# Shared experts' pieces dealt five to each routing, and all masks of the second attention made by GpSimd at the end of the expert stage

### What does this kernel compute?

```python
x = x + _L0_xattn_ref(ctx, ctx, _layernorm(x), mask_1x1xSxS2, ...)
# L0 FFN: shared experts plus the top 2 of 8 experts
shared_out = einsum(silu(einsum(x, shared_gate)) * einsum(x, shared_up), shared_down)
router_probs = softmax(einsum(x, router))
topk_probs, topk_idx = top_k(router_probs, 2)
expert_out = einsum(silu(gate) * up, experts_down)
x = x + routed + shared_out
# L1 attention: 4 batches, 16 heads, a mask of its own for each batch
scores = jnp.where(mask, -1e9, scores)
x = x + softmax(scores) @ v @ Wo.T + bo
x = x + _L1_ffn_ref(_layernorm(x), ...)   # quantised MLP
```

### What does the change do?

Each engine's order in the groups is rewritten. Before, routing `s + 1` ran with all six pieces of the shared experts of group `s`. Now the pieces are numbered through (`shared(n)`), four run in the opening, five with each of the seven further routings, and the last ten behind the last routing; piece order puts the next group's first `gate_up` between a group's two `down`s. A fourth set of high and low rows is kept, on the memory that the keys and values of the second attention take later. The table is made in three parts with pieces between them, and 8 filler matmul calls stand where 14 stood. The masks of all four batches are made by GpSimd behind its last scatter, on memory of the expert weights, with eight operations; VectorE's eight mask operations in the second attention are gone. ScalarE's order is rewritten in the same way and is not shown.

```diff
-ROWSETS, XSETS = 4, 3
+ROWSETS, XSETS = 4, 4
+PARTS, OPENING, STEADY = 6, 4, 5
...
-                if layer == 1 and t % TB == 0:
-                    dve.wait_ge(s_m, 2 * (t // TB) + 2)
...
-            def mask_of(b):
-
-                of = sb["mask"][:, batch(b), :]
-                dve.tensor_scalar(of, sb["m1"][:, batch(b), :], 0.0, None, ALU.is_equal).then_inc(s_m, 1)
-                dve.wait_ge(s_m, 2 * b + 1)
-                dve.tensor_scalar(of, of, HUGE, NEG, ALU.mult, ALU.add).then_inc(s_m, 1)
...
+            pool.wait_ge(q_down, NQ + 2)
+            for b in range(B):
+                part = slice(b * TB, (b + 1) * TB)
+                pool.tensor_scalar(sb["mask1"][:, part, :], sb["m1"][:, part, :], 0.0, None, ALU.is_equal).then_inc(s_mask, 1)
+            for b in range(B):
+                part = slice(b * TB, (b + 1) * TB)
+                pool.wait_ge(s_mask, b + 1)
+                pool.tensor_scalar(sb["mask1"][:, part, :], sb["mask1"][:, part, :], HUGE, NEG, ALU.mult, ALU.add)
...
-            def turn_ahead(s, j):
-                if s + 2 < NG:
-                    turn(s + 2, j)
-
-            def group(s):
-                turn_ahead(s, 0)
-                gate_up(s, 0, 0)
-                if s + 1 < NG:
-                    route_back(s + 1)
-                gate_up(s, 0, 1)
-                turn_ahead(s, 1)
-                gate_up(s, 1, 0)
-                turn_ahead(s, 2)
-                gate_up(s, 1, 1)
-                if s + 1 < NG:
-                    find(s + 1, s + 2 == NG)
-                down(s, 0)
-                turn_ahead(s, 3)
-                down(s, 1)
-                if s + 2 < NG:
-                    route(s + 2)
+            def shared(n):
+
+                s, k = divmod(n - 1, PARTS) if n else (-1, PARTS - 2)
+                if k == PARTS - 2:
+                    if s + 1 < NG:
+                        gate_up(s + 1, 0, 0)
+                elif k < 3:
+                    gate_up(s, (k + 1) // 2, (k + 1) % 2)
+                else:
+                    down(s, (k - 3) // 2)
+
+            def turn_ahead(r, j):
+                if r + 2 < NG:
+                    turn(r + 2, j)
+
+            def routing(r):
+                n = OPENING + STEADY * r
+                turn_ahead(r, 0)
+                shared(n)
+                route_back(r + 1)
+                shared(n + 1)
+                turn_ahead(r, 1)
+                shared(n + 2)
+                turn_ahead(r, 2)
+                shared(n + 3)
+                find(r + 1, r + 2 == NG)
+                turn_ahead(r, 3)
+                shared(n + 4)
+                if r + 2 < NG:
+                    route(r + 2)
 
             route(0)
             turn(1, 0)
             pe.wait_ge(sb["split_low"], PIECES)
-            gate_up(0, 0, 0)
+            shared(0)
             route_back(0)
             turn(1, 1)
-            gate_up(0, 0, 1)
+            shared(1)
             turn(1, 2)
+            shared(2)
             find(0)
             turn(1, 3)
+            shared(3)
             route(1)
-            turn(2, 0)
-            gate_up(0, 1, 0)
-            route_back(1)
-            turn(2, 1)
-            gate_up(0, 1, 1)
-            find(1)
-            turn(2, 2)
-            down(0, 0)
-            turn(2, 3)
-            down(0, 1)
-            route(2)
-            for s in range(1, NG):
-                group(s)
-            keep_busy(pe, sb, pX, 14)
+            for r in range(NG - 1):
+                routing(r)
+            for n in range(OPENING + STEADY * (NG - 1), PARTS * NG + 1):
+                shared(n)
+            keep_busy(pe, sb, pX, 8)
...
+            def routing(r):
+                n = OPENING + STEADY * r
+                low_ahead(r, 0)
+                compare(r + 1)
+                shared(n)
+                rank_of(r + 1)
+                choose(r + 1)
+                shared(n + 1)
+                low_ahead(r, 1)
+                shared(n + 2)
+                low_ahead(r, 2)
+                describe(r + 1)
+                shared(n + 3)
+                places(r + 1)
+                if r + 2 == NG:
+                    dve.tensor_tensor(behind[:], totals, base[:], ALU.add).then_inc(behind_ok, 1)
+                shares(r + 1)
+                addresses(r + 1)
+                low_ahead(r, 3)
+                shared(n + 4)
...
+            rest = OPENING + STEADY * (NG - 1)
+            table(0, [
                 lambda: dve.tensor_scalar(room[:], totals, HALF / 2 - 0.5, 1.0 / HALF, ALU.add, ALU.mult),
                 lambda: dve.tensor_scalar(room[:], room[:], MAGIC, None, ALU.add),
                 lambda: dve.tensor_scalar(room[:], room[:], -MAGIC, None, ALU.add),
                 lambda: dve.tensor_tensor_scan(ends[:], sb["ones"][:, 0:NE], room[:], 0.0, ALU.mult, ALU.add),
-                lambda: dve.tensor_tensor(starts[:], ends[:], room[:], ALU.subtract),
+                lambda: dve.tensor_tensor(starts[:], ends[:], room[:], ALU.subtract)])
+            shared(rest)
+            shared(rest + 1)
+            table(5, [
                 lambda: dve.tensor_tensor(later[:], per_half(nth[:]), per_expert(ends[:], NH), ALU.is_ge),
                 lambda: dve.tensor_reduce(owner[:], later[:], AX.X, ALU.add),
                 lambda: dve.tensor_scalar(owner[:], owner[:], float(NE - 1), None, ALU.min),
                 lambda: dve.tensor_tensor(oneh[:].rearrange("p (n e) -> p n e", e=NE), per_half(owner[:]),
-                                          per_expert(nth[:, 0:NE], NH), ALU.is_equal),
+                                          per_expert(nth[:, 0:NE], NH), ALU.is_equal)])
+            shared(rest + 2)
+            shared(rest + 3)
+            table(9, [
...
-                    sb["mask"] = own("mask1", [P, T, SK])
+                    sb["mask"] = sb["mask1"]
                     sb["w1"], sb["w2"] = own("w1", [P, G, HID]), own("w2", [P, KH, D])
                 attention_phase(nc, dram, sb, layer)
 
+        with ExitStack() as early:
+            for name in ("xh_fourth", "xl_fourth"):
+                sb[name] = early.enter_context(nc.sbuf_tensor(name, [P, G, GW], F32R))
         keep("K1", [P, B, G, HQ * SK])
         keep("V1", [P, B, G, CK, P // 2])
         sb["rep"] = [ctx.enter_context(nc.sbuf_tensor(f"rep{i}", [P, G * CK * P], F32)) for i in range(2)]
         sb["sx"] = [ctx.enter_context(nc.sbuf_tensor(f"sx{i}", [P, ST, ROW], F32)) for i in range(2)]
         sb["y_in"] = [ctx.enter_context(nc.semaphore(f"first_in{n}")) for n in range(3)]
         attention_weights(ctx, 1)
+        with ExitStack() as early:
+            sb["mask1"] = early.enter_context(nc.sbuf_tensor("mask1_early", [P, T, SK], F32))
         moe = ExitStack()
         sb["rt"] = moe.enter_context(nc.sbuf_tensor("rt", [P, G, NE], F32))
         sb["W"] = moe.enter_context(nc.sbuf_tensor("W", [P, CH, WC], F32R))
@@ -2309,6 +2307,7 @@
         sb["tag"] = "_f0"
         moe_phase(nc, dram, sb)
         moe.close()
+        keep("mask1_room", [P, T, SK])
```

More of the change, by code:

```diff
@@ L506, in attention_phase @@
         if layer == 1:
-            s_m, s_abs, s_tot, s_q, s_clip, y_in = (sem(n) for n in (
-                "first_step", "abs_sums", "abs_total", "quant_step", "clipped", "y_in"))
+            s_abs, s_tot, s_q, s_clip, y_in = (sem(n) for n in (
+                "abs_sums", "abs_total", "quant_step", "clipped", "y_in"))
             head_turned, head_copied, w_rounded = (sem(n) for n in ("head_turned", "head_copied", "w_rounded"))
@@ L1098, in step @@
                     split_router()
-                if layer == 1 and t == -4:
-                    mask_of(0)
                 if has(-1):
@@ L1120, in step @@
                     first_units(t)
-                if layer == 1 and -2 <= t < B - 3:
-                    mask_of(t + 3)
                 if has(2):
@@ L1176, in moe_phase @@
         zeros, behind = sbt("zeros", [P, ST // 2, ROW]), sbt("behind", [P, NE], mybir.dt.int32)
-        behind_ok, tail_zeroed = sem("behind_ok"), sem("tail_zeroed")
+        behind_ok, tail_zeroed, s_mask = sem("behind_ok"), sem("tail_zeroed"), sem("mask_step")
         base = sbt("base", [P, NE])
@@ L1189, in moe_phase @@
             own_set = lambda n, shape, d: groups.enter_context(nc.sbuf_tensor(n + tag, shape, d))
-            xh, xl = ([sb[n + "_first"], second, own_set(n + "_third", [P, G, GW], F32R)]
+            xh, xl = ([sb[n + "_first"], second, own_set(n + "_third", [P, G, GW], F32R), sb[n + "_fourth"]]
                       for n, second in (("xh", xh_second), ("xl", xl_second)))
@@ L1538, in high, with shared, norm_ahead, high_ahead @@
                 act.activation(hh[c][:], hf[c][:], ACT.Copy).then_inc(hh_ok, 1)
[L1540 to L1564, removed]
+            def shared(n):
+                s, k = divmod(n - 1, PARTS) if n else (0, PARTS)
+                if k in (0, 2):
+                    silu(s, k // 2)
+                if k in (1, 3):
+                    high(s, k // 2)
```

(82 more changed lines are left out.)

### What did one profiled run look like?

One profiled execution on the slowest core, in us unless ns is written; L12 is line 12 of the kernel. 1 busy time (PEld: TensorE's weight loads), 2 busy tenths in 40 slices (PEclk: granted clock), 3 DMA queues, 4 the chain that ended last, 5 costly groups with the idle time before them and its releaser, 6 DMA issues. The chain is left out here.

```text
span 861.6 us, 24135 instructions
## 1 busy us (share of the span) xinstructions
PE 782.1 (91%) x9200; PEld 650.6 (76%) x9215; DVE 713.7 (83%) x1406; ACT 626.2 (73%) x1168; POOL 575.5 (67%) x665
## 2 busy tenths in 40 slices
PE   9799999999689897899997699999999789999995
PEld 8688888888467676799997588888788545556563
DVE  5699998887767776688875898999899679999996
ACT  3688888887544523688852489888788589999995
POOL 2545878746065664177774998799988797777551
PEclk9999999999999999999999799999999999999997
DMA  7700111000022226467645766000303200005000
GB/s 235 165 3 3 51 52 39 3 3 2 1 87 83 91 79 223 123 216 223 212 137 165 272 98 100 3 3 3 51 3 50 38 7 26 31 25 86 32 25 30
DMA packets 49056, 66.34 MB, mean 77 GB/s; under 512 B 10096, under 2 KB 37360, under 8 KB 48944
## 3 DMA queue, kind: packets, MB, share of 16 engines
q1 hardware_dynamic: 32192, 36.69, 14.6%
q0 software_dynamic: 15136, 27.53, 12.6%
q10 hardware_dynamic: 1616, 0.58, 0.3%
HBM read 34.76 MB, written 25.84 MB: 70 GB/s over the span
## 5 line engine op out<-in xcount | busy, mean ns | idle before, releaser
L592 POOL TENSOR_TENSOR sm_a<-sm_a,mx_a 128x1232 f32<-128x1232 f32 x64 | 144.1, 2251 | 78.7 <-DVE mx_a L989 78.5
L1283 POOL DMA_INDIRECT mixed<-rep,qidx_f x78 | 76.5, 981 | 48.0 <-DVE rep L1894 25.4
L759 PE MATMUL pT_a<-ident,pr_a 128*128 128x128 f32 x640 | 92.9, 277 | 1.8 <-ACT pr_a L890 1.7
L989 DVE TENSOR_REDUCE mx_a<-sm_a 128x16 f32<-128x1232 f32 x64 | 91.8, 1435 | 2.0
L890 ACT ACTIVATE pr_a<-sm_a 128x1232 f32<-128x1232 f32 x64 | 79.1, 1235 | 16.8 <-POOL sm_a L592 16.8
L759 PEld LDWEIGHTS pT_a<-ident,pr_a 128*128 128x128 f32 x640 | 75.8, 144 | 3.7 <-ACT pr_a L890 2.8
L783 PE MATMUL pA_a<-aw,ot_a 128*128 128x256 f32 x256 | 66.2, 381 | 1.0 <-DVE x L1007 0.9
L2078 PE MATMUL pS<-b,dg 128*128 128x512 f32 x124 | 59.1, 599 | 4.1 <-PEq L470 4.1
L1277 POOL DMA_INDIRECT slots<-sx,idx_f x32 | 31.4, 982 | 37.9 <-DVE idx_f L1742 29.1
L900 ACT ACTIVATE V<-pT_a 128x512 f32<-128x512 f32 (+1 forms) x96 | 47.1, 529 | 9.5 <-PE pT_a L759 8.6
L774 PE MATMUL pO_a<-rep,V 128*32 128x128 f32 x1024 | 52.2, 276 | 1.4 <-DVE ot_a L1002 1.4
(11 more groups left out here) (378 smaller groups left out, 2599.7 us busy)
## 6 DMA issues: line engine op xcount, KB each, us to landing
sx<-slots SPq DMA_DIRECT2D x39, 272.0 KB
x<-x_in SPq DMA_DIRECT2D x4, 1024.0 KB, 9.2
x<-mixed POOLq DMA_DIRECT2D x4, 1024.0 KB, 9.5
out_x<-x SPq DMA_DIRECT2D x32, 128.0 KB, 1.7
rep<-gu_in SPq DMA_DIRECT2D x10, 256.0 KB, 3.3
slots<-zeros_f SPq DMA_DIRECT2D x9, 272.0 KB, 3.2
ha<-mixed SPq DMA_DIRECT2D x2, 1024.0 KB, 7.9
w<-w_in SPq DMA_DIRECT2D x2, 1024.0 KB, 12.2
```

The costliest lines, as they stand in the source:

```text
L592: pool.tensor_tensor(heads, heads, mx[u][:].rearrange("p (h a) -> p h a", a=1).broadcast_to([P, HEADS, SK]), ALU.subtract).then_inc(shifte ...
L759: mm = pe.transpose(pT[:, (J * t + j) % 2, (n % 4) * P:(n % 4 + 1) * P], pr[u][:, g, c * P:(c + 1) * P], sb["ident"][:])
L989: dve.tensor_reduce(mx[u][:], sm[u][:].rearrange("p (h k) -> p h k", k=SK), AX.X, ALU.max).then_inc(maxed, 1)
L1283: pool.indirect_dma_start(dram["mixed"][:], bass.IndirectOffsetOnAxis(qidx[:, at:at + 1], 0), ys[q % 2][:, j, :], None).then_inc(out_moved ...
```

### What were the times without the change?

| what | us |
|---|---|
| median of three runs | 864.79 |
| the profiled execution's own time | 863.36 |
| its span in the trace | 861.6 |
| TensorE (PE) busy | 782.1 (91%) |
| TensorE weight loads (PEld) busy | 650.6 (76%) |
| VectorE (DVE) busy | 713.7 (83%) |
| ScalarE (ACT) busy | 626.2 (73%) |
| GpSimd (POOL) busy | 575.5 (67%) |
| expert stage's groups, TensorE | from about 229 to 341.6 in the span |
| quads | from about 345 to 460 |
| second attention | begins at about 471 |

### What happened to the run time?

The kernel now needs 0.88% more time.

The change makes the kernel slower: 873.71 us (median of ten runs, 869.17 to 876.27) against 864.87 us. The ratio is 1.0088, with a 95% interval of 1.0064 to 1.0113. That is 8.8 us more, where 9 us less had been forecast.

The account below looks back on a forecast made before the run. It took TensorE's short waits in the expert stage's first part and GpSimd's idle time before the second attention as bounds: minus 9 to 10 us and plus 1 us, together minus 9, 856 us, range 849 to 862.

Parts of the forecast that it names:

- 13 us of masks: Second attention's head: eight mask operations moved from VectorE to GpSimd, at 1.63 us for 128x616, make 13 us.
- charged 3 us: Boundary after the expert stage: GpSimd idled only 9.96 us after its last scatter, so the next phase opens about 3 us later.
- The row that gave 1.63 us each: Profile row the forecast used to size the masks: a GpSimd operation of 128x616 took 1.63 us.
- the prediction's own rule: Opening of the second attention: 13 us of GpSimd masks set against 9.96 us of idle time, about 3 us later.
- the last scatter starts at least four pieces (5.6 us) sooner: End of expert routing: ten pieces behind the last routing instead of six; the 3.8 us before the transposes shrink by about 3.
- VectorE's tighter spacing: Expert stage's first part: tighter spacing for the same VectorE work, and the table cut in three, give 1 us back.
- the gain of 9 to 10 us in this stage: Expert stage's first part, routing and shared experts: sum of the forecast's terms there, minus 9 to 10 us.
- rows being there when TensorE is done: Before the first expert transposes: rows ready when TensorE ends, so the 3.8 us from 341.57 to 345.34 shrink by about 3.
- the wait on hl: TensorE before the down-projection matmuls: a piece of about 1.4 us covers most of it, taking 6 of 9.8 us.
- VectorE's relief: Second attention's head: eight mask operations leave VectorE, one of 1.65 us before the first masking; about 2 us leave that path.
- The way to the other side: Strongest contrary case: stage gives only 2 us, masks at 2 us each delay second attention by 7; near 870 us; slower 0.07.

### Why was the prediction wrong?

**Main cause: GpSimd's idle time was not free.** The prediction took the 9.96 us between GpSimd's last scatter and the next phase as room, set 13 us of masks against it, and charged 3 us. The time from the end of the scatter to the opening (SyncE's first load) grew by 9.8 us instead, from 9.5 to 19.3. At this boundary the next phase did not open sooner than about 9.1 us behind GpSimd's last operation in any kernel. Before, that delay ran beside loads and statistics that also start from the last scatter: GpSimd's scatter ended at 461.42, and VectorE's last operation at 470.64, 0.28 us ahead of the opening.

```profile
470.48 0.16 DVE L150 SCALAR_TENSOR_TENSOR nm<-mv,rs 128x2 f32<-128x2 f32 x1
...
470.92 0.99 SPq L576 DMA_DIRECT2D ha<-mixed  x2
```

So there was less than 0.4 us of room, and what ends GpSimd's part of the phase later pushes the opening by nearly as much. The phase opened 9.13 us behind GpSimd's last operation in the changed kernel (477.51 to 486.64) and with the masks alone (474.50 to 483.63), and 9.14 us behind it when a single memset of 0.1 us was put there, late, behind VectorE's statistics (472.46 to 481.60). With this memset and nothing else changed the kernel took 872.9 us against 863.3. With only the masks moved to GpSimd it took 872.6 us, and with the same masks made by ScalarE in the same gap 863.6 us against 864.5. So the main cause of the 8.8 us is shown: the masks end GpSimd's part of the phase 10.2 us behind its last scatter, and the opening follows.

What the 9.1 us are made of is not shown. In the order of the instructions only a branch stands there, and then the barrier of all engines. The Trainium skill, "Runtime: NRT & Kernel Launch", section "Instruction fetch mechanics", says that a taken branch whose target is outside the fetched window forces a fetch before the engine goes on. The traces show no such fetch here: of the packets of the instruction queues none starts in these 9.1 us in the changed kernel, with the masks alone or with the late memset (there none between 458.5 and 483.5).

**The size of the masks was overrated, and it did not help.** The eight operations took 10.1 us, not 13: 7.38 us for four from bytes and 2.71 us for four from floats. The row that gave 1.63 us each was of an operation on two tensors, and the masks read one. By the prediction's own rule (subtract the idle time) they would have cost 0.1 us, so it was the rule that brought the loss and not the size.

**The routings did not get shorter.** The prediction said that with ten pieces left behind the last routing instead of six, the last scatter starts at least four pieces (5.6 us) sooner, and that VectorE's tighter spacing costs 1 us. Both terms failed, and with them the gain of 9 to 10 us in this stage. Counted from the first router matmul, the last addresses came 3.4 us later (103.7 us against 100.3). With only the order of the pieces changed the kernel took 867.3 us, plus 3.9; of this the trace has 2.9 us in the stage (122.6 against 119.7) and 1.8 ahead of it. Five pieces with each routing instead of six took work off TensorE, but by the order of the programs a routing is a serial loop: router matmul, ScalarE's copy of the logits, turning back, VectorE's compare and rank, its low halves through one transposing bank, the next router matmul. In the stretch 253:321 after, five routings and a bit, TensorE was busy 54.57 of 68.00 us, where it had been busy 59.23 of 66.00. Between two routings stood 12.4 to 15.2 us after and mostly 13.2 before. When TensorE turned the logits back before the first piece of each routing, the last addresses came 2.8 us sooner than with the new order alone and the median fell by 1.5 us. That supports the loop as a cause and sizes a part of it. With VectorE's low halves moved ahead of the ranking the last addresses came 2.9 us later and the median was 6 us higher, so that step is not the one that paces the loop; which one does is not shown.

The worst routing after, on TensorE's timeline: the third transposes wait 2.31 us for the low half of the second, and the piece behind the wait runs at 0.63 us a matmul instead of 0.39.

```profile
299.91 0.40 PE L1212 MATMUL pGU_f<-xh_first,W 128*128 128x512 f32 x1
302.61 0.43 PE L1298 MATMUL pX_f<-ident,rows_third_f 128*128 128x128 f32 x2 [2.31 <-DVE xl_third_f L1666]
302.78 0.70 PE L1210 MATMUL pGU_f<-xh_first,W 128*128 128x512 f32 x1
303.27 0.63 PE L1211 MATMUL pGU_f<-xl_first,W 128*128 128x512 f32 x1
```

And VectorE in that time: all of this stands between the copy of the turned logits and the low half (the last line) that TensorE waits for.

```profile
297.33 0.19 DVE L1675 COPY lt_f<-pL_f 128x32 f32<-128x32 f32 x1 [0.74 <-PE pL_f L1312]
...
298.33 1.22 DVE L1757 TENSOR_TENSOR x<-pD_f,x 128x1024 f32<-128x1024 f32 x1
...
300.47 0.42 DVE L1693 TENSOR_REDUCE rank_f<-gt_f 128x32 f32<-128x256 f32 x1
...
301.45 0.68 DVE L1746 TENSOR_TENSOR hf_f<-pGU_f,sg_f 128x512 f32<-128x512 f32 x1
302.05 0.42 DVE L1666 TENSOR_TENSOR xl_third_f<-pX_f,xh_third_f 128x256 fp32r<-128x256 f32 x1
```

**The end of the stage hangs on the last addresses, not on TensorE's pieces.** The prediction counted on rows being there when TensorE is done. SyncE issues the first loads 14.9 us behind the last addresses before (325.95 to 340.88), 14.7 us behind them after (332.59 to 347.24) and 15.0 us with the new order alone (330.83 to 345.86), after the last scatters have landed. So addresses that come later move the quads by as much. TensorE waited 2.84 us for rows after the change, where it had waited 0.49.

**Right:** the piece between the two downs covers the wait on hl, the low halves of the hidden rows. TensorE's waits on it in the groups went from 10.4 to 2.7 us, 7.7 us where 6 were forecast. They came back as waits on the low halves of x, from 6.6 to 16.9 us: 10.3 us more, where the 1 us for VectorE's spacing had been set.

**The second attention** was to gain 2 us from VectorE's relief, and about that came. From its opening to the first memset of the MLP it takes 2.7 us less after the change (216.4 against 219.1), 1.5 us less with GpSimd's masks alone and 1.2 us less with ScalarE's; in the four other kernels, with the masks still on VectorE, it takes 219.0 to 220.0. GpSimd paces the head: its first shift of the scores starts 9.9 us after its first memset before, 9.2 us after it in the changed kernel.

**The way to the other side** was named: VectorE can't follow and the stage gives only 2 us, and masks of 2 us each delay the second attention by 7, near 870 us. (By its own rows that delay is 16 less 9.96, or 6 us.) Both halves occurred in kind: the stage lost 3.2 us, and the masks delayed the opening by 9.8, through what stands behind them and not by running 2 us each.

**What stays open.** By the medians the masks alone cost 9.3 us and the order alone 3.9, together 13.2, but the whole change costs 8.8 us. Counted in the traces from the first router matmul to the end, which leaves out the unchanged part, it is 8.0 and 2.4 us, together 10.4, and 9.9 for the whole change: there the two parts add up. The unchanged part ahead of it (the keys and the first attention) took 1.7 to 3.3 us more in every one of the seven other profiled executions than in that of the kernel before, at a lower granted clock in 24:28 (below). Whether that is chance or comes with the kernels isn't known. The medians contain this part too, so a difference of a few us between two kernels is not all due to their edits.

### What carries over to other kernels?

An engine's idle time ahead of a phase's end is room only as far as the boundary isn't already waiting for that engine: compare the end of its last operation with the opening of the next phase in several places before work is put there, and give late work to the engine whose last operation isn't what the boundary waits for. When pieces are dealt among the steps of a serial loop, taking work off the busiest engine need not shorten the loop, as its chain of small dependent steps is still there; trace one turn of the loop over all engines and add up that chain first.

### What did the runs show of the hardware?

**Behind GpSimd's last operation.** In all eight profiled kernels GpSimd starts the next phase 9.6 to 10.0 us behind its last operation of the expert stage, be it a scatter, a mask or a memset. In the three where that operation is a mask or the memset, the others stand ready and the phase opens 9.13 to 9.14 us behind it. VectorE passes the same boundary within 0.33 us (its last operation ends at 470.64 before, and its next starts at 470.97). The length is not the same at every boundary: into the MLP GpSimd stood idle for only 4.73 us in the kernel before.

```profile
690.03 0.10 POOL L2011 MEMSET powers_m<- 128x4 f32 x1 [4.73 <-POOLq L470]
```

**GpSimd and VectorE together.** While GpSimd wrote the float masks (474.80 to 477.51), two VectorE operations on 128 x 2 elements took 0.62 and 0.65 us:

```profile
476.04 0.16 DVE L143 TENSOR_TENSOR rs<-root_first_f 128x2 f32<-128x2 f32 x1 [0.51 <-ACT root_first_f L136]
476.23 0.62 DVE L145 TENSOR_TENSOR var_first_f<-var_first_f,rs 128x2 f32<-128x2 f32 x1
476.89 0.65 DVE L147 TENSOR_SCALAR var_first_f<-var_first_f 128x2 f32<-128x2 f32 x1
477.57 0.16 DVE L149 TENSOR_TENSOR rs<-root_first_f,var_first_f 128x2 f32<-128x2 f32 x1
```

In the kernel before they took 0.16 and 0.17 us. The Trainium skill, "SBUF — State Buffer", section "SBUF: two separate sides", says that the port pair that VectorE and GpSimd share is an exclusive lock held for a whole instruction. The trace agrees: the third and fourth float mask ran from 476.15 to 476.85 and from 476.82 to 477.52, and the two slow operations ended with them, at 476.85 and 477.54. The operation at 476.04, which ended as the second mask did, and the first one behind the masks took their usual 0.16 us.

**TensorE's clock.** Granted clock by stretch, in shares of 2.4 GHz: in 24:32, ahead of all changes, it was 1.00 before and 0.50 (1.2 GHz) after. In 24:28 it was 0.50 to 0.57 in all seven changed kernels. In 487:495, when TensorE came back after 12.5 us without a matmul, it was 0.50. In 302:306, behind the 2.31 us wait in the worst routing, it was 0.61.

The rows of the changed kernel:

```profile
24.00:32.00 8.00, 6.21 (x37) 5.53 (x38) 4.64 (x11) 2.06 (x6) 0.53 (x1) 0.50 1.34 212
...
487.00:495.00 8.00, 5.54 (x33) 4.46 (x34) 3.14 (x6) 2.75 (x7) 7.51 (x12) 0.50 0.91 290
...
302.00:306.00 4.00, 3.39 (x16) 2.52 (x16) 2.11 (x7) 1.86 (x4) 1.04 (x2) 0.61 0.18 70
```

The columns are the stretch, its length, the busy time and count of TensorE, weight loads, VectorE, ScalarE and GpSimd, the granted clock, the share of the DMA engines and GB/s.
